# One order of steps for the whole layer, 14 greedy visits with skipped weights, three of them early

### What does this kernel compute?

```python
xn = _layernorm(x)
x = x + attn(xn) + ffn(xn)                       # x: (4, 2048, 2048) f32
# attn: 16 heads, 4 kv heads, 128 wide, rotary, linear attention
qf, kf = elu(q) + 1, elu(k) + 1
state += k_s[:, None] * v_s[None, :]; z += k_s   # along the sequence
out = (q_s @ state) / (q_s . z + 1e-6)           # then out @ Wo.T
# ffn: 8 experts of 1408, each token goes to two; and one shared expert of 5632
top_w, top_i = top_k(softmax(x @ router_w.T), 2)
routed = sum over the two of top_w * (silu(x @ w_gate) * (x @ w_up)) @ w_down
shared = sigmoid(x @ shared_gate_w) * ((silu(x @ sw_gate) * (x @ sw_up)) @ sw_down)
```

### Which lines change?

Every step of the layer, from the first key projection to the last shared step, now stands in one list that all engines follow. Each PSUM bank has one count of fills and one semaphore for "emptied", and all weights, the attention's too, go through the one ring of 11 pieces.

- Normalization takes main blocks only, pipelined over three engines (statistics with `bn_stats`); the shared gate is a ninth column of the router's matmul. Prefix blocks are normalized in bf16 and transposed between key and value projections.
- Main keys and values are made before the prefix's. Rotary's exponential runs on batches of 8 items. Scores take the four heads of a kv head in one matmul of 512 columns.
- Routing is computed among the projections. 14 visits (2,800 columns, 26 blocks): the next size goes to the expert with most tokens left. If none are left, the visit's indices point past the weights and the gathers leave the slot as it was; its matmuls still run.
- Instead of rows, token numbers are scattered, and rows are gathered from the normalized array by them. Nothing is zeroed in DRAM.
- The first three visits (336, 336, 312) are interleaved with query projections, attention and output projection; the other 11 with the shared expert by estimated PE time.

```diff
-VM = 384
-NFULL = 2 * NT // VM
+VSIZE = [336, 336, 312, 296, 256, 256, 256, 256, 112, 104, 104, 80, 48, 48]
+VM = max(VSIZE)
...
+ORDER = [0, 1, 2, 3, 4, 5, 6, 7, 8, 9, 10, 11, 12, 13]
+EARLY = 3
 def make_schedule():
...
+    order = list(front)
+    visits = [("rx", ORDER[0], s) for s in range(VSUB[ORDER[0]])]
+    for k in range(EARLY):
+        visits += routed(k)
+    order += merge(main, visits)
...
+    visits = []
+    for k in range(EARLY, NV):
+        visits += routed(k)
+    order += merge(shared[:-9], visits)
     ct = 0
-    while si < len(shared):
-        if shared[si] == ("sd", NU - 1, 0):
+    for step in shared[-9:]:
+        if step == ("sd", NU - 1, 0):
             order += [("cb", c, 0) for c in range(ct, TCH)]
             ct = TCH
-        order.append(shared[si])
-        si += 1
+        order.append(step)
         for _ in range(2):
             if ct < TCH:
                 order.append(("cb", ct, 0))
                 ct += 1
     return order
...
+def merge(one, two):
+    all_one, all_two = sum(map(cost, one)), sum(map(cost, two))
+    out, done_one, done_two, k = [], 0.0, 0.0, 0
+    for step in one:
+        out.append(step)
+        done_one += cost(step)
+        if step[0] == "wo" and step[2] < 3:
+            continue
+        while k < len(two) and done_two * all_one <= done_one * all_two:
+            out.append(two[k])
+            done_two += cost(two[k])
+            k += 1
+    return out + two[k:]
...
+        def bank_free(t, n, i):
+            bank, before = FILL[n][i]
+            if before:
+                t.wait_ge(s_free[bank], before)
...
+            for i in range(TCH + 3):
+                if i < TCH:
+                    main_statistics(i)
+                if 1 <= i <= TCH:
+                    main_normalize(i - 1)
+                if 2 <= i < TCH + 2:
+                    main_cast(i - 2)
+                if i >= 3:
+                    keep_logits(i - 3)
+                if TCH <= i:
+                    prefix_statistics(i - TCH)
...
+            def scores(n, i):
+                g, c = i // TCH, i % TCH
+                t.wait_ge(s_fin, 3 + g)
+                bank_free(t, n, 0)
+                t.matmul(PS[3][:, :], OAB[:, KM + g * NT + c * 128:KM + g * NT + c * 128 + 128], heads4(g, c),
+                         start=True, stop=True).then_inc(s_grp, 1)
...
+                v.tensor_scalar(rt(R8, R8 + NV), rt(M, M + NV), 8.0, float(ABSENT), ALU.is_lt, ALU.mult)
...
+            def gather_piece(n, src, j, c, last, width=PIECE):
+                ring_free(n)
+                col = j * NIDX + c
+                g.indirect_dma_start(piece(n, width), None, src.ap(),
+                                     bass.IndirectOffsetOnAxis(ap=IDX[:, col:col + 1], axis=0),
+                                     bounds_check=last, oob_is_err=False).then_inc(s_piece[n % NRING], 16)
```

More of the change, by code:

```diff
@@ L51, with covers @@
-VSIZE = visit_sizes()
+VSIZE = [336, 336, 312, 296, 256, 256, 256, 256, 112, 104, 104, 80, 48, 48]
+VM = max(VSIZE)
 NV = len(VSIZE)
 VSUB = [(n + 127) // 128 for n in VSIZE]
+NBLK = sum(VSUB)
 VROW = [128 * sum(VSUB[:j]) for j in range(NV + 1)]
 NSLOT = VROW[NV]
+YROW = [sum(VSIZE[:j]) for j in range(NV + 1)]
+HP = 384
+def covers(sizes):
+    state = {c: [(c, 1)] for c in range(1, NE + 1)}
+    for s in reversed(sizes):
+        nxt = {}
+        for c, pairs in state.items():
+            for left, most in pairs:
+                nxt.setdefault(c, []).append((max(left + s, s + c), max(most, s + 1)))
+                taken = max(-(-left // c), most)
+                if c < NE and taken <= s:
+                    nxt.setdefault(c + 1, []).append((left + taken, max(most, taken)))
+        state = {}
+        for c, pairs in nxt.items():
+            best, kept = 1 << 30, []
+            for left, most in sorted(set(pairs)):
+                if most < best:
+                    kept.append((left, most))
+                    best = most
+            state[c] = kept
+    return min(left for pairs in state.values() for left, _ in pairs) > 2 * NT
@@ new lines, with routed @@
+EARLY = 3
+def make_schedule():
+    front = []
+    halves = [("pt", i // 2, i % 2) for i in range(2 * TCH)]
+    items = [("mk", i, 0) for i in range(8)] + [("mv", i, 0) for i in range(TCH)]
+    front += [("px", 0, 0), ("px", 1, 0)]
+    for i, item in enumerate(items):
+        front.append(item)
+        if i == 0:
+            front.append(("t2", 0, 0))
+            front.append(("px", 2, 0))
+        if i == 4:
+            front += [("rk", 0, 0), ("gr", 0, 0)]
+        if i >= 4:
+            front.append(halves.pop(0))
+            if len(halves) % 2 == 0 and 8 - len(halves) // 2 + 2 < TCH:
+                front.append(("px", 8 - len(halves) // 2 + 2, 0))
+    while halves:
+        front.append(halves.pop(0))
+        if len(halves) % 2 == 0 and 8 - len(halves) // 2 + 2 < TCH:
+            front.append(("px", 8 - len(halves) // 2 + 2, 0))
+    for i in range(TCH):
+        front += [("pv", i, 0), ("ro", 0, i)]
+    front.append(("ex", 0, 0))
+    for i in range(8):
+        front.append(("pk", i, 0))
+        if i == 2:
+            front.append(("fx", 0, 0))
+        if i >= 3:
+            front.append(("ro", 1, i - 3))
+    front += [("ro", 1, i) for i in range(5, 8)] + [("ex", 1, 0)]
+    main = []
+    turn = 0
+    for i in range(2 * H):
+        main.append(("q", i, 0))
+        if i == 1:
+            main.append(("fx", 1, 0))
+        if i >= 1:
+            main.append(("ro", 2 + (i - 1) // 8, (i - 1) % 8))
+            if (i - 1) % 8 == 7:
+                main.append(("ex", 2 + (i - 1) // 8, 0))
+        if i >= 10 and (i - 10) % 8 == 0:
+            main.append(("fx", 2 + (i - 10) // 8, 0))
+        if 3 <= i <= 18:
+            k = i - 3
+            if k >= 1:
+                main.append(("sb", k - 1, 0))
+            if k <= 14:
+                main.append(("sa", k, 0))
+        if i >= 19:
+            main += attention_step(turn)
+            turn += 1
+    main += [("ro", 5, 7), ("ex", 5, 0)]
+    main += attention_step(turn)
+    turn += 1
+    main += attention_step(turn) + [("fx", 5, 0)]
+    turn += 1
+    while turn < 34:
+        main += attention_step(turn)
+        turn += 1
+    main.append(("xo", 0, 0))
+    for fq in range(4):
+        main += [("wo", fq, ctg) for ctg in range(4)]
+    def routed(k):
+        j = ORDER[k]
+        steps = [("rg", j, i) for i in range(IFCH)]
+        for ft in range(4):
+            steps.append(("rd", j, ft))
+            if k + 1 < NV and ft < VSUB[ORDER[k + 1]]:
+                steps.append(("rx", ORDER[k + 1], ft))
+        return steps
+    order = list(front)
[3 more added lines that the diff above has]
+    order += merge(main, visits)
@@ L111, in make_schedule, with attention_step, cost @@
     return order
+def attention_step(n):
+    steps = []
+    if n < 32:
+        steps.append(("as", n, 0))
+    if 1 <= n <= 32:
+        steps.append(("an", n - 1, 0))
+    if n >= 2:
+        steps.append(("af", n - 2, 0))
+    return steps
+def cost(step):
+    kind, a, _ = step
+    if kind in ("mk", "mv", "pv", "pk", "q"):
+        return 3.5
+    if kind == "rg":
+        return 32 * max(VSIZE[a] / 2.4 + 3, 48) / 1000
+    if kind == "rd":
+        return VSUB[a] * IFCH * 0.217
+    return {"ro": 0.25, "sa": 0.4, "sb": 0.4, "as": 0.3, "an": 0.6, "af": 0.3, "wo": 7.0, "rx": 1.3,
+            "sg": 14.0, "sd": 19.2}.get(kind, 0.0)
@@ L119, with after @@
+STEP_PIECES = [pieces_of(step) for step in SCHED]
 PIECE0 = [sum(STEP_PIECES[:n]) for n in range(len(SCHED) + 1)]
-PIECE_READ = []
+def after(step):
+    return GROUP0[POS[step] + 1]
+FREED = []
 for _n, (_k, _a, _b) in enumerate(SCHED):
-    _g = GROUP0[_n]
-    if _k == "rg":
-        PIECE_READ += [_g + 1, _g + 2]
+    if _k == "mk" and _a % 2 == 0:
+        FREED.append(after(("pk", _a + 1, 0)))
+    elif _k == "mv" and _a == 0:
+        FREED += [after(("pv", TCH - 1, 0))] * 4
+    elif _k == "q" and _a % 2 == 0:
+        FREED.append(after(("q", _a + 1, 0)))
+    elif _k == "wo" and _b == 0:
+        FREED += [after(("wo", _a, 3))] * 4
+    elif _k == "rg":
+        FREED += [GROUP0[_n] + 1, GROUP0[_n] + 2]
@@ L126 @@
     elif _k == "sg":
-        PIECE_READ += [_g + 3, _g + 4]
+        FREED += [GROUP0[_n] + 3, GROUP0[_n] + 4]
     elif _k in ("rd", "sd"):
[L129 to L135, removed]
+        FREED += [GROUP0[_n + 1]] * 3
+PIECE_STEP = [n for n, k in enumerate(STEP_PIECES) for _ in range(k)]
+assert all(FREED[n - NRING] <= GROUP0[PIECE_STEP[n]] for n in range(NRING, len(FREED)))
@@ new lines, with bank_plan @@
+RBANK = [0, 1, 4]
+PAIRS = [[2, 3], [5, 6]]
+def bank_plan():
+    fills, plan, r, q = [0] * 8, [], 0, 0
+    for kind, a, b in SCHED:
+        if kind in ("mk", "mv", "pv", "pk"):
+            banks = [[2, 5, 6][a % 3]]
+        elif kind == "q":
+            banks = [2]
+        elif kind in ("ro", "as"):
+            banks = [3]
```

(221 more changed lines are left out.)

1503 lines of the change are left out of this document (605 added, 898 removed).

### What does the profiler show before the change?

The page is one execution under the profiler, slowest core; times in us unless marked ns, Lnnn a source line. Parts: engine busy times, 40 slices in busy tenths (PEclk is TensorE's granted clock), DMA queues, the critical chain, the costliest instruction groups (busy, mean ns, idle before and its releaser), DMA issues.

```text
span 2972.9 us, 36265 instructions; the slowest of 8 cores (2950.5 to 2972.9 us)
## 1 busy us (share of the span) xinstructions
PE 2405.8 (81%) x13508; PEld 1272.9 (43%) x13508; DVE 603.9 (20%) x1357; ACT 404.4 (14%) x795; POOL 567.0 (19%) x671
## 2 busy tenths in 40 slices
PE   4568878665879769798887979898988999898469
PEld 3453433333335435344453636454544544343124
DVE  3434445333111001010000101110102101111322
ACT  4422323222001010111101010001010000000000
POOL 0000120000113222222222222223222322222210
PEclk9659889676889889898998999999999999999789
DMA  9523364100449999999999999999999999998573
GB/s 310 169 46 68 80 169 78 29 1 1 90 100 174 185 182 173 192 170 185 179 181 180 176 185 156 175 169 180 171 172 170 157 173 168 170 165 167 173 167 119
DMA packets 130456, 442.62 MB, mean 149 GB/s; under 512 B 14704, under 2 KB 15216, under 8 KB 126064
## 3 DMA queue, kind: packets, MB, share of 16 engines
q0 software_dynamic: 96048, 347.75, 70.2%
q1 hardware_dynamic: 33088, 84.17, 8.5%
q10 hardware_dynamic: 1152, 8.39, 0.8%
HBM read 690.44 MB, written 68.16 MB: 255 GB/s over the span
## 4 chain that ended last, share of the span: by engine, by line
PE 59%; DMA 27%; issue 5%; DVE 4%; ACT 2%; DVEq 1%; POOL 1%; another core or an unknown queue 0%; ACTq 0%; SPq 0%; POOLq 0%
PE ps L609 17%; PE ps L626 10%; DMA y_slots<-YST 8%; PE ps L569 7%; PE ps L577 6%; DMA U<-sw_gate_up 4%; PE ps L590 4%; PE ps L378 3%; DMA U<-w_down_b,U 3%; DMA U<-sw_down_b 3%; DMA WA<-sw_gate_up 2%; PE ps L471 2%; PE ps L529 2%; PE ps L366 2%; PE ps L396 2%
## 5 line engine op out<-in xcount | busy, mean ns | idle before, releaser
L609 PE MATMUL ps<-XN,WA 128*128 128x512 bf16 x1344 | 305.3, 388 | 59.1 <-DMA WA<-sw_gate_up 56.1
L609 PE MATMUL ps<-XN,U 128*128 128x512 bf16 x1472 | 329.0, 384 | 25.2 <-DMA U<-sw_gate_up 24.6
L609 PEld LDWEIGHTS ps<-XN,U 128*128 128x128 bf16 x1472 | 144.5, 99 | 201.4 <-issue 35.0
L609 PEld LDWEIGHTS ps<-XN,WA 128*128 128x128 bf16 x1344 | 133.0, 100 | 223.0 <-issue 74.5
L1189 POOL DMA_INDIRECT WA<-w_gate_up,U x159 | 150.9, 949 | 348.0 <-PE ps L569 91.6
L929 DVE TENSOR_TENSOR A<-GSR,ps 128x384 bf16<-128x384 f32 (+8 forms) x143 | 60.8, 425 | 683.8 <-PE ps L577 613.5
L1189 POOL DMA_INDIRECT U<-w_gate_up,U x127 | 121.1, 954 | 410.3 <-PE ps L569 103.2
L569 PE MATMUL ps<-KV,WA 128*128 128x384 bf16 (+8 forms) x1264 | 158.6, 278 | 38.9 <-ACT YST L1102 37.6
L590 PE MATMUL ps<-WA,A 128*128 128x512 bf16 x738 | 176.7, 391 | 16.4 <-DMA WA<-w_down_b,U 7.9
L937 DVE TENSOR_TENSOR A<-GS,ps 128x512 bf16<-128x512 f32 x88 | 60.6, 688 | 628.2 <-PE ps L609 628.2
L590 PE MATMUL ps<-U,A 128*128 128x512 bf16 x582 | 147.0, 403 | 40.4 <-DMA U<-w_down_b,U 19.0
(11 more groups left out here) (195 smaller groups left out, 2412.1 us busy)
## 6 DMA issues: line engine op xcount, KB each, us to landing
y_slots<-YST SPq DMA_DIRECT2D x120, 256.0 KB
U<-sw_gate_up POOLq DMA_DIRECT2D x46, 512.0 KB
WA<-sw_gate_up POOLq DMA_DIRECT2D x42, 512.0 KB
x_slots<-YST SPq DMA_DIRECT2D x1, 15360.0 KB, 95.3
WA<-x_prefix ACTq DMA_DIRECT2D x8, 1024.0 KB, 10.0
OA<-x_main SPq DMA_DIRECT2D x8, 1024.0 KB, 25.7
WA<-wq_oc POOLq DMA_DIRECT2D x16, 512.0 KB, 7.2
WA<-sw_down_a POOLq DMA_DIRECT2D x16, 512.0 KB
```

The costliest lines, as they stand in the source:

```text
L609: ins = t.matmul(PS[PAIRS[k % 2][half]][:, :], piece(p + half)[:, ic * 128:(ic + 1) * 128], XN[:, ic * NT + tt * 512:ic * NT + tt * 512 + ...
```

### What were the times without the change?

| | |
|---|---|
| time of 3 runs, median | 2968.37 us (2960.82 to 3034.93) |
| profiled execution, slowest core | span 2972.9 us (cores 2950.5 to 2972.9) |
| PE busy | 2405.8 us (81%), 13,508 matmuls |
| DVE, ACT, POOL busy | 603.9, 404.4, 567.0 us |
| granted TensorE clock, mean of core 1 | 0.896 |
| read from HBM, written | 690.44 MB, 68.16 MB |
| gathers and casts (queue 0) | 347.75 MB, 70.2% of 16 engines' span |
| chain that ended last | PE 59%, DMA 27%, issue 5%, DVE 4% |

### What was predicted before the run?

PE was taken to bound the kernel, with the DMA beside it once the experts run. PE's busy time less two savings plus remaining idle time, 2406 - 180 - 35 + 270, gave 2460 us, range 2370 to 2580.

### Faster or slower?

The kernel now needs 14.8% less time.

| | before | after |
|---|---|---|
| median of 4 runs | 2968.84 us (2960.82 to 3034.93) | 2549.23 us (2525.44 to 2609.17) |
| profiled execution, span | 2972.9 us | 2523.7 us (cores 2435.9 to 2523.7) |
| PE busy | 2405.8 us (81%) | 2190.9 us (87%) |
| PE not busy | 567 us | 333 us |
| moved by the gathers and casts of queue 0 | 347.75 MB | 259.60 MB |

The kernel is faster: ratio 0.8515, interval 0.8474 to 0.8556. The 449 us between the two profiled executions are 215 us of PE work and 234 us of PE's idle time.

A forecast was written before the change was run, and what follows sets the result against it.

The forecast's parts named there:

- PE's work falls by 215 us, to 2191: Whole kernel: routed gate and up 95 us less, routed down 42, attention perhaps 45, about 180 together, plus 35 from clock.
- The 35 us: Attention: 520 us of its work, run between dense expert matmuls, gets clock 0.98 for 0.72 to 0.8, saving 35 us.
- Eight or nine visits hold tokens, the others load nothing, and PE then sets the pace: Late stage: some 10 weight sets of 17 MB take under 1,000 us, below 1,400 us of PE work.
- Three early visits fill the waits of attention: Before 760 us: about 235 us of PE work fills waits on DVE and ACT; 100 MB move while DMA is free.
- 270 us of idle time stay: Whole kernel: PE idle time, 567 us before, falls to 270; first loads, normalization, in-order waits and tail stay.
- counter-case: Early visits: one in-order list stalls PE, skipped gathers cost DMA time, ending near 3000 us; within 2% 0.03, slower 0.02.

### Why was the prediction right, and where a step missed?

The main cause of the result is that the late stage of the kernel is no longer bound by the transfer of expert weights. The kernel before loaded 13 experts' weights per core, empty visits' too, at a DMA share of 1.0 from 900 to 2700 us; the changed one loads eight. With the empty visits' weights loaded again and nothing else changed it took 2745 to 2760 us in place of 2525 to 2530, and PE waited 174 us for routed weights between 1800 and 2500 us, at a mean granted clock of 0.77 in place of 0.90. No other part that was undone alone cost more than 75 us.

The time was forecast at 2460 us, 2370 to 2580; it is 2525 and 2530. Point by point:

- *PE's work falls by 215 us, to 2191.* It was 2190.9 us, and that the sum came out so exactly is chance. Routed gate and up fell from 576 to 463 us and down from 324 to 266, together by 171 us where 137 were forecast. All the rest, put at 80 us (45 for leaner attention, 35 for a higher clock), gave 44. The 35 us were not worked out from any row: attention's work was to run at the late stage's clock of 0.98, and from 110 to 760 us it was 0.91.
- *Eight or nine visits hold tokens, the others load nothing, and PE then sets the pace.* The counts were right, and from 760 to 1800 us PE is busy 1012 of 1040 us at clock 1.00. The waits behind the output rows' stores, 84 us before, are gone.
- *Three early visits fill the waits of attention.* Right in kind: by 760 us PE was idle 151 us in place of 243, and had 92 us more work behind it. (Their weights are 52 MB by the measure that the forecast uses for the late stage, 17 MB a set; its 100 MB count them as fp32.) But with the early visits moved behind attention the kernel lost only 50 to 75 us, since the restructured attention is denser by itself: PE busy 175 of 220 us at clock 0.94. The forecast read the idle time of the old attention (PE busy only 101 of 160 us, at 0.72) as what the visits would fill; a good part of it was no longer there. Its first projection starts at 110 us, not 224. With sizes, early visits and skipping all undone, what was left of the change (the normalization, the one list, attention's new form, the gathered token rows) took 2811 us, a ratio of 0.946, 157 us under the kernel before.
- *270 us of idle time stay.* This is the term that was mis-sized: it was 333 us. The tail came as read (69 and 70 us of waits for the shared weights in it, after and before). The missing part is the empty visits, where PE was idle 80 us of 500 at clock 0.90. The prediction had them as free of transfer and said only in its counter-case that skipped gathers might cost something. With the gathers of five empty visits left out and their matmuls kept, the kernel took 2417 us, PE was busy 351 of 360 us there at clock 1.00, and core 1 was idle 267 us in all, about the 270 forecast.
- *The counter-case*, everything coupled in order and the gain given back near 3000 us, did not come. Waits of rotary, masks and evictions between 300 and 760 us are about 65 us in all on PE, none over 3.8 us.

What a skipped gather does to PE is only known in part. It takes GpSimd 1.0 us to issue, and a step of an empty visit has two of them beside 1.6 us of narrow matmuls (32 at 0.05 us). But PE didn't mostly wait for ring slots. On core 1, 45.9 us of the idle time of routed gate and up stand inside groups of 16 matmuls, where the kernel has no wait at all; cores 0 to 3 have 32 to 46 us of such pauses, cores 4 to 7 under 1 us. Without the gathers 3 to 4 us of them are left on cores 0 to 3. On cores 4 to 7 it was the wait for the shared expert's down weights that shrank, from between 26 and 31 us to 4 or 5.

Of the clock this case shows the following: PE's mean granted clock was 1.00 while it was 97% busy, 0.90 in the stretch with short pauses beside skipped gathers, 0.77 where it waited for weights. So a wait costs PE more than its own length. The same 13,388 matmuls kept core 1's PE busy 2125 us without the five visits' gathers (mean clock 0.95), 2191 us with them skipped (0.93) and 2226 us with every weight loaded (0.89). Of the 132 us between the first two of these, half is idle time and half is slower matmuls. The Trainium skill, "TensorE: Matmul & The Clock Gate", Part 1, says that the throttled state is the default and activity releases it; the trace agrees.

The Trainium skill, "DMA: Bandwidth & Descriptors", section on the anatomy of one DMA, puts a fixed cost of about 2 us on each DMA from GpSimd whatever its bytes. The runs here show only the 1.0 us on GpSimd for a gather with no bytes; none measures its time to completion.

What stays open: why PE pauses inside groups of narrow matmuls beside gathers (with every weight loaded there are still 11 to 20 us of it on cores 0 to 3), and why on cores 0 to 3 alone, which take some 60 us longer than cores 4 to 7 while the skipped gathers are there; and how the 157 us divide among normalization, the list, the score matmuls and the end of the waits for stores. These weren't tried apart.

### What carries over to other kernels?

When two engines are each near their bound in a stage, take from both or expect nothing: here smaller visits made the kernel 30 to 50 us slower while the DMA set the pace, and 58 us faster once it did not. A transfer that is skipped by its index removes the bytes, not the instruction, and it isn't free for the engines beside it: leaving out 170 skipped gathers was worth 110 to 125 us. When a wait has no releaser in the profile, look where in the program it stands before you name a cause: a pause inside a run of matmuls without a wait is no wait for a buffer. When estimating what filler work can win, first ask how much of the idle time the rest of the change removes.

### What did the runs show of the hardware?

- A gather whose indices all lie past the source keeps GpSimd busy as long as a full one: 1005 ns on average over the 308 gathers of gate and up weights, both with the empty visits' weights skipped and with them loaded. Its rows leave small packets: with six empty visits the page counts 42,216 packets under 512 B, with all weights loaded 16,104, and the total is 124,292 in both; the difference, 26,112, is six visits by 34 gathers by 128 rows. It moves next to no bytes on queue 0 (259.60 MB for 363.30 MB).
- Beside gathers PE pauses inside groups of 16 narrow matmuls that have no wait between them, 0.3 to 1.3 us at a time, on cores 0 to 3: 32 to 46 us in all with skipped gathers, 11 to 20 us with every weight loaded, 3 to 4 us without the gathers of five visits. With the old visit sizes it is 22 to 29 us, on another chip. Cores 4 to 7 have under 1.5 us in each of these runs. What the pauses are isn't shown.
- The page's "HBM read" counts skipped gathers as if they had been read: 723.14 MB both with skipped and with loaded weights, and 550.12 MB when the gathers of five visits were left out (173 MB, five sets of 34.6 MB in fp32). The queue rows, not this line, tell what moved.
- PE was granted 1.00 of its clock over 1040 us at 97% busy with all eight cores at the same work. On the narrow steps without their gathers, busy 351 of 360 us, it was 1.00 too.
